# A fused sequence kernel whose host lays out the weights, with the hi/lo split of the weights moved into the first four iterations

**Profiler page.** How to read it: one execution, slowest core, us unless ns; L and a number is a source line. 1 busy time by engine, 2 the same in 40 slices (tenths; PEclk the granted TensorE clock), 3 DMA queues, 4 the chain that set the end, 5 groups by cost and what they waited for, 6 DMA issues and landing times.

```text
span 2315.8 us, 51899 instructions
## 1 busy us (share of the span) xinstructions
PE 2160.1 (93%) x14117; PEld 1805.7 (78%) x14117; DVE 1843.7 (80%) x4980; ACT 1527.5 (66%) x2921; POOL 1095.6 (47%) x1350
## 2 busy tenths in 40 slices
PE   2366999999999999999999999999999999999997
PEld 2245888888888888888888888888888888888776
DVE  8666788888888888888888888888888888887763
ACT  4465676667766677666777667676676766767552
POOL 5543554445544455444554445544455444554321
PEclk8577999999999999999999999999999999999999
DMA  5201111222112221122221222212222112221111
GB/s 150 65 26 36 56 51 47 64 64 64 50 46 64 64 64 58 37 64 64 64 61 35 64 64 64 63 34 61 64 64 64 35 60 64 64 64 38 62 40 34
DMA packets 90061, 132.61 MB, mean 57 GB/s; under 512 B 20379, under 2 KB 63559, under 8 KB 90006
## 3 DMA queue, kind: packets, MB, share of 16 engines
q1 hardware_dynamic: 87496, 126.12, 18.4%
q10 hardware_dynamic: 2510, 5.83, 0.8%
HBM read 55.17 MB, written 76.74 MB: 57 GB/s over the span
## 4 chain that ended last, share of the span: by engine, by line
issue 44%; PE 27%; POOL 9%; DVE 7%; ACT 6%; POOLq 1%; DVEq 0%; ACTq 0%
PE bank L1644 5%; PE bank L1545 5%; POOL CB L934 4%; PE bank L1600 3%; PE bank L1575 2%; DVE NF L1274 2%; ACT L1039 2%; POOL XD L885 2%; PE bank L1718 2%; PE bank L1702 2%; POOL RS L919 1%; PE bank L1577 1%; PE bank L1576 1%; POOL RS L898 1%; PE bank L1692 1%
## 5 line engine op out<-in xcount | busy, mean ns | idle before, releaser
L1545 PE MATMUL bank<-w_hi,XHI 128*128 128x512 f32 (+1 forms) x1560 | 623.0, 399 | 0.0
L1545 PE MATMUL bank<-w_lo,XHI 128*128 128x512 f32 (+1 forms) x1560 | 555.1, 356 | 0.0
L1545 PE MATMUL bank<-w_hi,XLO 128*128 128x512 f32 (+1 forms) x1560 | 554.6, 355 | 0.0
L1180 DVE SCALAR_TENSOR_TENSOR CX<-bank,cw,CX 128x252 f32<-128x252 f32 (+5 forms) x804 | 335.6, 459 | 62.2 <-ACT CX L977 62.0
L934 POOL TENSOR_TENSOR CB<-CB,CM 48x252 f32<-48x252 f32 (+5 forms) x402 | 293.1, 729 | 153.5 <-ACT CM L962 142.6
L1545 PEld LDWEIGHTS bank<-w_hi,XLO 128*128 128x128 f32 x1560 | 295.5, 189 | 46.9
L1545 PEld LDWEIGHTS bank<-w_lo,XHI 128*128 128x128 f32 x1560 | 297.0, 190 | 41.2
L1545 PEld LDWEIGHTS bank<-w_hi,XHI 128*128 128x128 f32 x1560 | 296.7, 190 | 41.2
L962 ACT ACTIVATE T<-bank 64x512 f32<-64x512 f32 x256 | 151.4, 591 | 261.9 <-PE bank L1634 257.2
L898 POOL TENSOR_TENSOR RS<-VE,half_neg 128x1 f32<-128x1 f32 x65 | 35.5, 546 | 370.7 <-DVE VE L1372 370.7
L925 POOL TENSOR_TENSOR RB<-m_gt,AS 128x512 fp32r<-128x512 f32 x134 | 165.0, 1231 | 56.9 <-DVE AS L1446 56.9
(11 more groups left out here) (295 smaller groups left out, 5375.1 us busy)
## 6 DMA issues: line engine op xcount, KB each, us to landing
carried<-T SPq DMA_DIRECT2D x65, 512.0 KB, 4.7
T<-carried SPq DMA_DIRECT2D x65, 512.0 KB, 3.8
out<-HB SPq DMA_DIRECT2D x129, 256.0 KB, 3.2
tables<-tab SPq DMA_DIRECT2D x8, 560.0 KB, 4.1
TB<-tables SPq DMA_DIRECT2D x64, 70.0 KB, 2.7
carried<-U SPq DMA_DIRECT2D x65, 64.0 KB, 3.5
XM<-carried SPq DMA_DIRECT2D x65, 64.0 KB, 4.7
XI<-in_x SPq DMA_DIRECT2D x128, 32.0 KB, 2.7
```

Source lines behind the costliest of these rows:

```text
L1180: inc(STT(CX[:, c, :, s:CS], src[:, :, 0:CS - s], cw[:, c, k:k + 1], CX[:, c, :, s:CS], ALU.mult, ALU.add), "conv")
L1545: ins = mm(bank[:, 0:c1 - c0], xs_[:, 1 - p, k, :], ws[:, k, c0:c1], start=(c0 == HID and k == 0 and n == 0), stop=(last == k and n == 2))
```

**Starting point.**

| what | value |
|---|---|
| measured time, median of 3 | 2318.59 us (2317.51 to 2318.93) |
| span of the profiled execution | 2315.8 us |
| PE busy | 2160.1 us (93%), 14117 matmuls |
| DVE busy | 1843.7 us (80%) |
| ACT busy | 1527.5 us (66%) |
| POOL busy | 1095.6 us (47%) |

**Reference program.**

```python
# token part: L = 1024, H = 128, N = 64
dtA = (-exp(inv_A_real) + 1j * A_imag) * exp(log_dt)[:, None]
Cc  = B * C * (exp(dtA) - 1) / A                    # C is x
h   = 2 * einsum('chn,hnl->chl', Cc, exp(dtA[:, :, None] * arange(L))).real
h   = concatenate([cls_tok, h], 1)
# attention branch, DM = 128, HID = 1024
u = layernorm(h)
m = gelu(u @ w_down.T + b_down)
a = sigmoid(gate1)
t = a * m + (1 - a) * hydra(hydra(m)) + m
h = h + u + t @ w_up.T + b_up
# feed-forward, 8 experts of rank 16, 15 router outputs
u = layernorm(h)
p = softmax(u @ router_W.T + router_b)               # top 8, mapped to experts -> w
h = h + u @ base_W.T + base_b + lora(u, A, B, w) * 2
```

**Change tried.** The host passes every weight already transposed and passes x once plain and once swapped, with the states on the partition axis. The prologue's transposes on TensorE, their copies, and the splits into two parts are gone. The raw weights are loaded next to one another; ScalarE rounds them and GpSimd forms the rests in iterations 0 to 3 (3, 2, 2 and 3 of ten pieces of 128x1024 or 128x1168 values). In the prologue the absolute value of the angle is a pass on ScalarE, no longer on VectorE. In the iterations the swap, the two transposes and the copy to `XTC` are gone; `XTC` is loaded by a DMA, double buffered, of 128 KB in place of two of 32 KB.

```diff
-                    STT(absf[:, b], frac[:, b], -1.0, frac[:, b], ALU.mult, ALU.max).then_inc(s_red, 1)
+                    STT(frac[:, b], near, ROUND, turns[:, :, :], ALU.subtract, ALU.subtract).then_inc(s_red, 1)
...
+                    act.activation(absf[:, c % 2], frac[:, c % 2], ACT.Abs).then_inc(s_sin, 1)
                     act.activation(sinv[:, c % 2], frac[:, c % 2], ACT.Sin, scale=-TURN).then_inc(s_sin, 1)
...
-                    for _ in range(PER_CHUNK):
-                        nxt = evacuate(k, nxt)
-                        k += 1
...
-                        TT(lo, cols, dst.bitcast(F32), ALU.subtract).then_inc(s_lo, 1)
...
+                act.dma_start(wu_raw[:, :], w_up_t).then_inc(raw_in, 16)
+                for k in range(KC):
+                    act.dma_start(w_raw[:, k, :], w_all[k]).then_inc(raw_in, 16)
+                act.dma_start(lb_raw[:, :], lora_b_t).then_inc(raw_in, 16)
...
+        RAW = [(wu_hi[:, :], wu_lo[:, :], wu_raw[:, :])] + \
+              [(w_hi[:, k, :], w_lo[:, k, :], w_raw[:, k, :]) for k in range(KC)] + [(lb_hi[:, :], lb_lo[:, :], lb_raw[:, :])]
+        PREPARED = (0, 3, 5, 7, len(RAW))
+        def prepared_in(i):
+            return range(PREPARED[i], PREPARED[i + 1]) if isinstance(i, int) and i + 1 < len(PREPARED) else ()
...
+                    def weights_rest():                     # GpSimd
+                        for n in prepared_in(i):
+                            pool.wait_ge(w_high, n + 1)
+                            high, rest, raw = RAW[n]
+                            pool.tensor_tensor(rest, raw, high.bitcast(F32), ALU.subtract).then_inc(w_rest, 1)
...
-                    swap()
                     kernel_q()
                     gram_back()
                     shift_imag()
                     shift_none()
                     skip()
+                    weights_rest()
                     root_y()
                     root_1()
...
+                    def weights_high():                     # ScalarE
+                        for n in prepared_in(i):
+                            act.wait_ge(raw_in, 16 * len(RAW))
+                            high, _, raw = RAW[n]
+                            act.activation(high, raw, ACT.Copy).then_inc(w_high, 1)
...
-                    keep_x()
                     keep_xs()
                     exp_decays()
                     keep_h(0, 0)
                     keep_h(0, 1)
                     squares(0)
                     squares(1)
+                    weights_high()
                     conv_first(0)
...
                     def s4d(b):
                         if A:
                             if b == 0:
-                                wait(pe, i, xtc=1, wsum=1, wi=2, vsum=1)
+                                wait(pe, i, wsum=1, wi=2, vsum=1)
+                                wait(pe, i - 1, gelu=1)
...
-                            tr(bK[:, 0:P], XI[:, p, :], ident[:, :])
-                            inc(tr(bK[:, P:2 * P], XSW[:, :, :].rearrange("p n r -> p (n r)"), ident[:, :]), "xt")
...
                     decay_sums()
-                    turn_x()
                     bases(0, 0, 1)
```

More of the change, by code:

```diff
@@ L52, in after, with build @@
         eng.wait_ge(self.sem, (n * self.per + j) * self.unit)
[L55 to L61, removed]
+def build(nc, x, cls_tok, log_dt, par_t, w_all, w_up_t, lora_b_t, w_down_t, b_down, b_up, gate1, in_x, in_z, in_bc, fc_t, out_t,
+          norm_t, conv_x, conv_x_b, conv_bc, conv_bc_b, dt_bias, A_log, hy_D, base_b, router_b, expert_map, out, pairs=64):
+    PAIRS, _, _, _, CS = x.shape
+    NHT, NST = 2 * PAIRS, x.shape[1] // 2
+    _, KC, DM = w_down_t.shape
+    HID = KC * P
+    DIN = in_x.shape[1]
     NH = A_log.shape[0]
     HD = DIN // NH
[L64 to L68, removed]
+    DST, TAPS, RK = 16, conv_bc.shape[1], 16
+    NE = lora_b_t.shape[0] // RK
+    NR = router_b.shape[0]
+    FW = w_all.shape[2]
     HALF = HID // 2
@@ L127, in build @@
         U = sb("U", [P, 2, 2, P])
-        XI = sb("XI", [P, 2, P])
+        XTC = sb("XTC", [P, 2, 2, 2, CS])
         TB = sb("TB", [P, 2, 2, NTAB])
         x_in = [sem("x_in_even"), sem("x_in_odd")]
+        raw_in, w_high, w_rest = sem("raw_in"), sem("w_high"), sem("w_rest")
         s_kept = [sem(f"s_kept{i}") for i in range(2)]
@@ L137, in ts @@
                 return sb(name, shape, dt, tmp)
[L139 to L145, removed]
+            w_raw, wu_raw, lb_raw = ts("w_raw", [P, KC, FW]), ts("wu_raw", [P, HID]), ts("lb_raw", [P, HID])
+            ow_s = ts("ow_s", [P, 2, DM])
             nw = ts("nw", [P, 2])
@@ L177, in build @@
             cosv, sinv, decay = (ts(n, [P, 2, HCH, 35]) for n in ("cosv", "sinv", "decay"))
[L178 to L184, removed]
+            vre, vim = ts("vre", [P, 2, HCH, 16]), ts("vim", [P, 2, HCH, 16])
+            px, py = ts("px", [P, HCH, 16]), ts("py", [P, HCH, 16])
             def tsem(name):
                 return tmp.enter_context(nc.semaphore(name))
[L189 to L193, removed]
+            s_small, s_first, s_tables, s_onehot = tsem("s_small"), tsem("s_first"), tsem("s_tables"), tsem("s_onehot")
+            s_pool, s_dve = tsem("s_pool"), tsem("s_dve")
+            s_masks, s_consts = tsem("s_masks"), tsem("s_consts")
             s_bias, s_sel = tsem("s_bias"), tsem("s_sel")
-            s_dup, s_par, s_tdt, s_exps = tsem("s_dup"), tsem("s_par"), tsem("s_tdt"), tsem("s_exps")
+            s_tdt, s_exps = tsem("s_tdt"), tsem("s_exps")
             s_sg, s_om, s_trig = tsem("s_sg"), tsem("s_om"), tsem("s_trig")
@@ L198, in build @@
             s_red, s_dec, s_sin, s_exp = tsem("s_red"), tsem("s_dec"), tsem("s_sin"), tsem("s_exp")
[L199 to L230, removed]
+            NSMALL, CHUNKS = 20, NHT // HCH
             block = tmp.enter_context(nc.Block())
@@ L239, in _ @@
                 sp.dma_start(ldt[:, :], log_dt.unsqueeze(0).broadcast_to([P, NHT])).then_inc(s_first, 16)
[L240 to L252, removed]
+                sp.dma_start(par[:, :, :], par_t).then_inc(s_first, 16)
@@ L253, in _ @@
+                for t in range(2):
+                    sp.dma_start(XTC[:, t, :, :, :], x[t]).then_inc(x_in[t], 16)
+                small(alog[:, :], A_log.unsqueeze(0).broadcast_to([P, NH]))
+                small(gate[:, :], gate1.broadcast_to([P, 1]))
+                small(emap[:, :], expert_map.unsqueeze(0).broadcast_to([P, NR]))
                 small(bias_s[:, 0, :], b_up.unsqueeze(0).broadcast_to([BIAS_ROWS, HID]))
                 small(bias_s[:, 1, :], base_b.unsqueeze(0).broadcast_to([BIAS_ROWS, HID]))
+                small(ow_s[:, :, :], out_t)
@@ L255, in _ @@
+                small(nw[:, :], norm_t)
+                small(wx[:, :], in_x)
+                small(wz[:, :], in_z)
+                small(wbc[:, :], in_bc)
+                small(fcT[:, :, :], fc_t)
+                small(cw[:, :, :], conv_x)
+                small(cb[:, :], conv_x_b)
+                small(cwb[:, :], conv_bc)
+                small(cbb[:, :], conv_bc_b)
                 small(rbias[:, :], router_b.unsqueeze(0).broadcast_to([P, NR]))
-                small(emap[:, :], expert_map.unsqueeze(0).broadcast_to([P, NR]))
@@ L257, in _ @@
                 small(dtb[:, :], dt_bias.unsqueeze(0).broadcast_to([P, NH]))
-                small(alog[:, :], A_log.unsqueeze(0).broadcast_to([P, NH]))
                 small(Dbc[:, :], hy_D.unsqueeze(0).broadcast_to([P, NH]))
                 small(bdn[:, :], b_down.unsqueeze(1))
[L261 to L270, removed]
+                small(wdT[:, :, :], w_down_t)
                 for c in range(CHUNKS):
@@ L280, in _ @@
                             sp.dma_start(TB[:, t, :, :], tables[t]).then_inc(x_in[t], 16)
-                            for b in range(2):
-                                sp.dma_start(XI[CS * b:CS * (b + 1), t, :],
-                                             x[:, 2 * t + b, :, :].rearrange("c n r -> c (n r)")).then_inc(x_in[t], 16)
                 for k in range(2):
@@ L296, in _ @@
                 pool.wait_ge(s_pool, 4)
+                pool.affine_select(out=evm[:, :], in_=ones[:, 0:NST], compare_op=ALU.is_equal, fill=0.0,
+                                   base=0, pattern=[[-2, NST]], channel_multiplier=1).then_inc(s_consts, 1)
+                pool.iota(lst_i[:, 0:16], pattern=[[1, 16]], base=0, channel_multiplier=0).then_inc(s_consts, 1)
+                pool.iota(lst_i[:, 16:32], pattern=[[16, 16]], base=0, channel_multiplier=0).then_inc(s_consts, 1)
+                for k, s in enumerate((512, 256, 768)):
+                    pool.iota(lst_i[:, 32 + k:33 + k], pattern=[[1, 1]], base=s,
+                              channel_multiplier=0).then_inc(s_consts, 1)
                 pool.affine_select(out=ident[:, :], in_=ident[:, :], compare_op=ALU.not_equal, fill=1.0,
@@ L306, in _ @@
                 pool.wait_ge(s_masks, 9)
```

(183 more changed lines are left out.)

48 lines of the change are left out of this document (7 added, 41 removed).

**Estimate beforehand.** The prediction took VectorE to bound the prologue and TensorE the even part. From 2318.6 us it took 20 for the prologue, added 15 for the first four iterations and took 33 for the even part: 2281 us, range 2263 to 2299.

**After the run.** Change in run time: -0.42%.

The kernel after the change takes 2308.26 us (2307.28 to 2310.96, 4 runs), the kernel before in the same series 2318.76 us. The ratio is 0.9958, 95% interval 0.9943 to 0.9972: faster by 10.5 us, where 37.6 us had been forecast, and outside the stated range.

What follows compares the result with a forecast made beforehand.

Steps and rivals of the forecast that it cites:

- which engine sets the pace in the even part: Even part: TensorE, busy 397.66 of 400 us at full clock, sets the pace; an iteration takes 32 us.
- what the first four iterations lose: First four iterations: about 26 us of GpSimd and 11.6 us of ScalarE work come back, partly in idle time; 15 us lost.
- the gain of the even part: Even part: two transposes of 272 ns leave TensorE in each of 64 iterations, 35 us, of which 33 us counted.
- that of the prologue: Prologue: VectorE, which sets the pace, loses 15 us of weight rests and 6.3 us of absolute values; 20 us counted.
- the main one: First four iterations: the added GpSimd and ScalarE work sits in front of chain links, the inverse roots and first convolution tap.
- What the shorter way of x gave back: First four iterations: the shorter way of x into the S4D product gives back about a microsecond per iteration.
- The strongest way to be slower: Whole kernel: a cross-engine chain holds the loop and the prologue gives only 12 us; 2345 us; chance of slower 0.03.
- Its first half: Loop: held by a chain across engines rather than by TensorE's work, so removing the transposes gives nothing.
- its second: First iterations: all 38 us of added GpSimd and ScalarE work land on the chain.

**Why the prediction was wrong.**

The change was forecast to save 37.6 us and saved 10.5. The direction was right, and so was the account of which engine sets the pace in the even part and of what the first four iterations lose; but the gain of the even part was put at three times its size and that of the prologue at twice. The first leaves 22 us of the forecast unpaid and the second 10.5; the two stretches behind the fourth GELU and behind the last one gave 3.0 us that no term had counted.

**The main cause: the transposes taken out of the even part were priced at their length, not at their slot.** Two matmuls of 272 ns leave TensorE in each iteration, and the forecast took 0.544 us x 64 less a little, 33 us. That term failed: it took the length of a matmul for what its removal gives back. Measured, the iteration fell from 32.09 to 31.88 us, 0.21 us, and the even part gained 10.7 us over 59 iterations. That TensorE's work sets the pace there was right: with two transposes of a constant tile put back the kernel took 2322.3 us in place of 2308.3, and the iteration 32.14 us. The price was wrong: with eight transposes put back it took 2359.5 us and 32.80 us per iteration, so one more costs about 0.11 us. The page of the profile says that matmuls are pipelined; the row gives the time from a matmul's start to its end, and the next one starts long before that end. The timeline before shows it at the very place: the two transposes start 0.10 us apart.

```profile
440.31 0.39 PE L1718 MATMUL bank<-RB,later 128*128 128x256 f32 x2
440.55 0.27 PE L1652 MATMUL bank<-ident,XI 128*128 128x128 f32 x1
440.65 0.27 PE L1653 MATMUL bank<-ident,XSW 128*128 128x128 f32 x1
440.68 0.48 PE L1563 MATMUL bank<-base_bias,row_sel 128*128 128x512 f32 x1
441.00 0.39 PE L1545 MATMUL bank<-w_hi,XHI 128*128 128x512 f32 x1
```

The same place after, without them:

```profile
441.54 0.39 PE L1568 MATMUL bank<-RB,later 128*128 128x256 f32 x2
441.76 0.39 PE L1418 MATMUL bank<-base_bias,row_sel 128*128 128x512 f32 x1
441.99 0.40 PE L1396 MATMUL bank<-w_hi,XHI 128*128 128x512 f32 x1
```

From the start of the last decay sum's row to the first weight matmul it is 0.69 us before and 0.45 us after: 0.24 us for both. The Trainium skill, page "TensorE: Matmul & The Clock Gate", sections "Step-by-step: what each phase is for" and "Back-to-back issue gap", states the same rule: the drain of one matmul overlaps the fill of the next, so a stream of them costs less each than a single one lasts. The trace agrees, with 0.11 us against a length of 0.27 us.

**The prologue was forecast to give 20 us and gave 9.5.** VectorE lost the 21 us of work that had been counted, 15 us of weight rests and 6.3 us of absolute values, and it had been busy 99% of a window of 20 us there. The step that failed is that nearly all of this would come off the end. The tables are computed in eight chunks. A chunk lost 2.68 us of VectorE work (788 ns and 3 x 631 ns) and became only 1.45 us shorter, from 7.21 to 5.76 us. The larger part of the difference went into the operations that stayed on VectorE: by their means they grew from 5.67 to 6.56 us per chunk, as GpSimd, busy 18.00 of 20 us, now works beside most of them. One of them, `frac`, took 0.74 us with no GpSimd operation beside it before, 1.11 us beside one after the change, and 0.74 us again when two of GpSimd's six products were left out; with these left out a chunk fell to 4.91 us and the kernel took 2302.0 us. The Trainium skill, page "SBUF — State Buffer", section "SBUF: two separate sides", says that a VectorE operation with two SBUF inputs and a GpSimd operation that reads SBUF take a shared pair of ports as an exclusive lock for a whole instruction, whichever starts first. The trace agrees: `frac` grew beside a GpSimd operation that had started 0.26 us earlier, while before the change VectorE's `turns` and a GpSimd sum that started in the same moment took 0.73 and 1.28 us, so there it was GpSimd that was held up. The rest went to waits that had been hidden: VectorE's idle time was 0.7 of 50 us before and 4.1 of 40 us after; in the whole prologue it stood 3.5 us for the cosines and 2.7 us for the store of a table.

**The first four iterations were forecast to lose 15 us and lost 14.2.** This step held, and of its reasons the main one, that the added work stands in front of links of the chain. With GpSimd's rests of the weights doubled (23.5 us more) the kernel took 24.1 us more, so that this work stands on the chain there. With ScalarE's roundings doubled (10.4 us more) it took 5.2 us more: about one rounding of each iteration delays the chain, the first, for which GpSimd waits. A lower TensorE clock is not the reason: the granted clock, which goes to and fro between its two levels there, was 0.66 on average from the first S4D matmul to the fourth GELU before (99.4 to 208.4 us) and 0.69 after (89.9 to 213.1 us). What the shorter way of x gave back, forecast as about a microsecond per iteration, no run measured by itself. The chain of waits after the change, in the third iteration (start us, us, what):

```profile
145.55 1.07 ACT w_hi L856
...
146.69 1.08 POOL w_lo L776
147.77 1.53 issue
149.30 2.65 POOL w_lo L776
...
151.94 0.68 POOL RS L735
```

`RS` is GpSimd's inverse root for the norm ahead of Hydra's output projection; ScalarE's scaling and then the projection wait for it, and it comes behind both rests.

**The strongest way to be slower, 2345 us, did not come about.** Its first half, that the transposes give nothing, is refuted by putting them back; its second, that the added work lands on the chain in full, is true of work added on top, but the first two iterations still had room: counted from GELU to GELU, the loss was 3.6, -0.8, 5.2 and 6.2 us, where GpSimd's rests are 7.7, 5.3, 5.3 and 7.7 us. In the second iteration the rests were done before VectorE had the variance that the next inverse root takes, and GpSimd waited another 1.19 us for it:

```profile
122.71 0.55 POOL L741 TENSOR_TENSOR RS<-VE,half_neg 128x1 f32<-128x1 f32 x1 [1.19 <-DVE VE L1223]
```

**Taking out and putting back agree.** The loop gained 0.21 us by losing two transposes and lost 0.27 us by getting two back. TensorE's idle time before the first LoRA matmul accounts for the difference. Over 49 iterations (440 to 2012 us) it was 4.4 us before the change, 6.4 us after it and 7.0 us with two transposes put back:

```profile
L1575 PE MATMUL bank<-lb_hi,HWS 128*128 128x512 f32 x98 | 43.7, 446 | 4.4
...
L1430 PE MATMUL bank<-lb_hi,HWS 128*128 128x512 f32 x98 | 43.6, 445 | 6.4 <-DVE HWS L1164 4.2
...
L1430 PE MATMUL bank<-lb_hi,HWS 128*128 128x512 f32 x98 | 43.8, 447 | 7.0 <-DVE HWS L1164 4.5
```

That is 0.04 us more idle per iteration after the change and another 0.01 us with the two back, so the two transposes themselves are worth 0.25 to 0.26 us in both directions, as the 0.24 us on the timeline say.

What stays open: why VectorE's `HWS`, for which TensorE waits there, comes later in the new loop; no run tried it.

**What to carry to other kernels.**

Price a matmul that is taken out of a dense stream by the distance between starts on the timeline, or by the growth when some are added, and never by the mean length of its row: here 0.11 us against 0.27 us. When work is taken from VectorE while GpSimd works beside it, ask which operations will now overlap, and expect those that remain to get longer: here one went from 0.74 to 1.11 us. Work moved out of a prologue into the filling of a pipeline is not free because engines idle there; it costs what it adds ahead of the operation that the chain waits for, less the time for which that operation would have waited anyway. Here 26 us of GpSimd work and 12 us of ScalarE work cost 14.2 us in four iterations, and a further 23.5 us on GpSimd cost 24.1 us.

**What was not expected of the hardware.**

A transpose of 128x128 float32 values cost 0.11 us at full clock inside a stream, six more of them per iteration adding 37.1 us over 64 iterations. A VectorE operation over 128x560 values with two inputs in SBUF (`frac`) took 0.74 us by itself and 1.11 us beside a GpSimd operation over 128x256 values that had started first; when VectorE's `turns` and a GpSimd sum started together, VectorE's kept 0.73 us and GpSimd's took 1.28 us. Over the prologue the remaining VectorE work became 16% longer (6.56 / 5.67).
